# First search over eight tiles, flag count ahead of the second adjacency products, one folded masked maximum

## What was changed

It does three things. The first part of step 0 becomes 8 tiles instead of 7, and its search runs after the maxima of those 8 tiles, not between later ones. In step 1 the first flag count stands ahead of the second adjacency products on TensorE, and these products are put between the first kept tiles, with ScalarE's and GpSimd's lists in the same order; the inversion of the row sums stands between the two halves of the pick. `read_cut` takes flag, hidden maximum and ties in one maximum over a tile `rest`, and leaves the count of equals out in step 0.

```diff
 STEPS_OF_CUT = (3, 5)
 RETRY = 8
 PADS = 8
-PARTS = (((0, 7), (7, T)), ((0, 6), (6, T)))
+PARTS = (((0, 8), (8, T)), ((0, 6), (6, T)))
 SUMS = 4
 
 EXACT = 32
...
         segs = [sb(f"seg{n}", [P, max(b - a for a, b in PARTS[n]), 1 + WINDOW[n]]) for n in range(STEPS)]
         prefix_flat = sb("prefix", [P, max((b - a) * (1 + WINDOW[n]) for n in range(STEPS) for a, b in PARTS[n])])
         done = sb("done", [P, T, top_w])
+        rest = sb("rest", [P, T, top_w + 2])
+        hidden = rest[:, :, top_w]
         work = sb("work", [P, T, top_w])
         first8 = sb("first8", [P, T, 8])
         equals = sb("equals", [P, T, 8])
...
                 logits(0, i)
                 for k in range(2 * i - 2, min(2 * i, T)):
                     u1_products(k)
-            first_tiles(0)
-            pe.wait_ge(s_ac, BANK_TILES[0][1])
+            count_opens(0, 0)
+            kept_transposed(0, 0)
+            kept_transposed(0, 1)
+            attention(0, 0)
+            kept_transposed(0, 2)
+            attention(0, 1)
+            kept_transposed(0, 3)
+            attention(0, 2)
+            kept_transposed(0, 4)
+            attention(0, 3)
+            kept_transposed(0, 5)
+            attention(0, 4)
+            attention(0, 5)
+            count_opens(0, 1)
+            kept_transposed(0, 6)
             transposed(a1, "ax", 0)
-            kept_transposed(0, 6)
-            attention(0, 5)
             kept_transposed(0, 7)
             attention(0, 6)
             kept_transposed(0, 8)
             attention(0, 7)
             kept_transposed(0, 9)
             attention(0, 8)
-            pe.wait_ge(s_ac, BANK_TILES[1][1])
-            transposed(a1, "ax", 1)
             kept_transposed(0, 10)
             attention(0, 9)
+            transposed(a1, "ax", 1)
             attention(0, 10)
             queries(1, 0)
             queries(1, 1)
-            pe.wait_ge(s_ac, T)
             transposed(a1, "ax", 2)
             queries(1, 2)
 
...
             pe.wait_ge(s_rc[0], T)
             for i in range(T):
                 u2_products(i)
-            for i in range(T):
+            count_opens(1, 0)
+            for i in range(3):
+                adj_product(1, i)
+            kept_transposed(1, 0)
+            kept_transposed(1, 1)
+            attention(1, 0)
+            adj_product(1, 3)
+            kept_transposed(1, 2)
+            attention(1, 1)
+            adj_product(1, 4)
+            kept_transposed(1, 3)
+            attention(1, 2)
+            adj_product(1, 5)
+            adj_product(1, 6)
+            attention(1, 3)
+            for i in range(7, T):
                 adj_product(1, i)
             nc.tensor.drain().then_inc(s_y, HELD)
-            first_tiles(1)
+            count_opens(1, 1)
+            kept_transposed(1, 4)
+            kept_transposed(1, 5)
+            attention(1, 4)
             for i in range(6, T):
                 kept_transposed(1, i)
                 attention(1, i - 1)
             attention(1, T - 1)
-            pe.wait_ge(s_part, 3 * T)
+            pe.wait_ge(s_part, len(part_turn))
 
             for c in range(NB + 1):
                 if c < NB:
...
                 row_mass(i)
                 update(i, i + 1, above)
 
-            def read_cut(t, n, w, values, lowest, kept_equal, is_open, kept_mass):
-
-                cuts, works = done[:, t, 0:w], work[:, t, 0:w]
-                flat_sums = prefix_flat[:, 0:n * (w + 1)]
-                sums = flat_sums.rearrange("p (t j) -> p t j", t=n)
+            def read_cut(n, at, size, values, lowest, mass_to, flag_to, count_to):
+
+                w = values.shape[2] - 1
+                cuts, works, others = done[:, at, 0:w], work[:, at, 0:w], rest[:, at, top_w - w:top_w]
+                flat_sums = prefix_flat[:, 0:size * (w + 1)]
+                sums = flat_sums.rearrange("p (t j) -> p t j", t=size)
                 prefix = sums[:, :, 0:w]
-                aim = target[:, t].unsqueeze(2).broadcast_to([P, n, w])
-                V.tensor_tensor_scan(flat_sums, segs[w > 8][:, 0:n, :].rearrange("p t j -> p (t j)"), values.rearrange("p t j -> p (t j)"), 0.0, ALU.mult, ALU.add)
+                aim = target[:, at].unsqueeze(2).broadcast_to([P, size, w])
+                V.tensor_tensor_scan(flat_sums, segs[w > 8][:, 0:size, :].rearrange("p t j -> p (t j)"), values.rearrange("p t j -> p (t j)"), 0.0, ALU.mult, ALU.add)
                 settle()
                 V.tensor_tensor(cuts, prefix, aim, ALU.is_ge)
                 V.tensor_tensor(works, prefix, aim, ALU.is_lt)
                 settle()
                 V.tensor_tensor(prefix, works, sums[:, :, 1:w + 1], ALU.mult)
-                V.tensor_scalar(is_open, cuts[:, :, w - 1], -1.0, 1.0, ALU.mult, ALU.add)
+                V.tensor_scalar(rest[:, at, top_w + 1], cuts[:, :, w - 1], -8.0, 8.0, ALU.mult, ALU.add)
+                if n == 0:
+                    V.tensor_tensor(others, cuts, values[:, :, 1:w + 1], ALU.mult)
                 settle()
                 V.scalar_tensor_tensor(out=works, in0=cuts, scalar=4.0, in1=values[:, :, 1:w + 1], op0=ALU.mult, op1=ALU.add)
-                V.tensor_reduce(kept_mass, prefix, axis=AX.X, op=ALU.max)
+                V.tensor_reduce(mass_to, prefix, axis=AX.X, op=ALU.max)
+                V.tensor_reduce(flag_to, rest[:, at, top_w - w:] if n == 0 else rest[:, at, top_w:top_w + 2], axis=AX.X, op=ALU.max)
                 settle()
                 V.tensor_reduce(lowest, works, axis=AX.X, op=ALU.min)
                 settle()
-                V.tensor_tensor(prefix, works, lowest.unsqueeze(2).broadcast_to([P, n, w]), ALU.is_equal)
-                settle()
-                V.tensor_reduce(kept_equal, prefix, axis=AX.X, op=ALU.add)
-
-            def find_ties(t, w, values, lowest, tied):
-
-                settle()
-                V.tensor_tensor(work[:, t, 0:w], done[:, t, 0:w], values[:, :, 1:w + 1], ALU.mult)
-                settle()
-                V.tensor_reduce(mass[:, t], work[:, t, 0:w], axis=AX.X, op=ALU.max)
-                settle()
-                V.tensor_tensor(tied, mass[:, t], lowest, ALU.is_ge)
+                if n == 0:
+                    return V.tensor_tensor(flag_to, flag_to, lowest, ALU.is_ge)
+                V.tensor_tensor(flag_to, flag_to, lowest, ALU.is_ge)
+                V.tensor_tensor(prefix, works, lowest.unsqueeze(2).broadcast_to([P, size, w]), ALU.is_equal)
+                settle()
+                V.tensor_reduce(count_to, prefix, axis=AX.X, op=ALU.add)
+                settle()
+                return V.scalar_tensor_tensor(out=flag_to, in0=count_to, scalar=8.0, in1=flag_to, op0=ALU.is_gt, op1=ALU.max)
 
             def list_equals(t, n):
 
...
                 V.copy_predicated(above[:, t], yes[:, t], mass[:, t])
                 settle()
 
-            def pick(n, part):
+            def pick_first(n, part):
                 a, b = PARTS[n][part]
                 cands, win = 8 * CHUNKS[n], wins[n]
                 for i in range(a, b):
...
                 for i in range(a, b):
                     V.max(win[:, i, 1:9], picked(i - a, n))
                 settle()
-                if WINDOW[n] > 8:
-                    for i in range(a, b):
-                        V.match_replace(out=picked(i - a, n), in_to_replace=win[:, i, 1:9], in_values=picked(i - a, n), imm_value=0.0)
-                    settle()
-                    for i in range(a, b):
-                        V.max(win[:, i, 9:17], picked(i - a, n))
-                    settle()
+
+            def pick_second(n, part):
+                a, b = PARTS[n][part]
+                win = wins[n]
+                for i in range(a, b):
+                    V.match_replace(out=picked(i - a, n), in_to_replace=win[:, i, 1:9], in_values=picked(i - a, n), imm_value=0.0)
+                settle()
+                for i in range(a, b):
+                    V.max(win[:, i, 9:17], picked(i - a, n))
+                settle()
 
             def find_cut(n, part):
                 a, b = PARTS[n][part]
-                t, tiles, win = slice(a, b), b - a, wins[n][:, a:b, :]
-                read_cut(t, tiles, WINDOW[n], win, cut[:, t], count[:, t], flags[:, t], kept[:, t])
-                if n == 0:
-                    find_ties(t, WINDOW[n], win, cut[:, t], lo[:, t])
-                settle()
-                V.tensor_tensor(mass[:, t], hidden[:, t], cut[:, t], ALU.is_ge)
+                t = slice(a, b)
+                read_cut(n, t, b - a, wins[n][:, a:b, :], cut[:, t], kept[:, t], flags[:, t], count[:, t]).then_inc(s_flag, 1)
                 if n == 1:
-                    V.tensor_scalar(lo[:, t], count[:, t], 8.0, None, ALU.is_gt)
-                settle()
-                V.tensor_tensor(flags[:, t], flags[:, t], mass[:, t], ALU.max)
-                settle()
-                V.tensor_tensor(flags[:, t], flags[:, t], lo[:, t], ALU.max).then_inc(s_flag, 1)
-                if n == 1:
```

(156 more changed lines are left out.)

## The computation

```python
def _top_p_attention(X, W1, W2, W3):
    q = X @ W1.T @ W2.T
    k = X @ W3.T
    probs = jax.nn.softmax(q @ k.T, axis=-1)
    idx = jnp.argsort(-probs, axis=-1)
    sp = jnp.take_along_axis(probs, idx, axis=-1)
    cs = jnp.cumsum(sp, axis=-1)
    keep_sorted = cs - sp < 0.9
    mask = jnp.zeros(probs.shape, dtype=bool).at[rows, idx].set(keep_sorted)
    A = probs * mask
    return A / jnp.maximum(A.sum(-1, keepdims=True), 1e-12)
R = S + jnp.eye(N)
R = R / R.sum(-1, keepdims=True)
Xf = Xa = X
for n in range(2):
    A = _top_p_attention(Xa, W1, W2, W3)
    Xf = R @ Xf
    Xa = A @ Xa
    Z = Z + Xf @ U1[n].T + Xa @ U2[n].T
h = layernorm(X + Z)
...
# x = x + h; then x + experts(layernorm(x)), top 2 of 64 experts, 128 -> 256 -> 128
```

## The kernel as it stood

| | us |
|---|---|
| time, median of 3 runs | 565.37 |
| lowest and highest | 564.39, 567.27 |
| the profiled execution's own time | 566.26 |
| its span in the profile | 564.6 |
| TensorE busy | 335.6 |
| VectorE busy | 327.5 |
| ScalarE busy | 146.0 |
| GpSimd busy | 77.1 |

### One profiled run, no edit

One profiled execution on the slowest core, in us unless ns is written; L12 is line 12 of the kernel. 1 busy time (PEld: TensorE's weight loads), 2 busy tenths in 40 slices (PEclk: granted clock), 3 DMA queues, 4 the chain that ended last, 5 costly groups with the idle time before them and its releaser, 6 DMA issues. The chain is left out here.

```text
span 564.6 us, 7150 instructions
## 1 busy us (share of the span) xinstructions
PE 335.6 (59%) x2092; PEld 276.0 (49%) x2092; DVE 327.5 (58%) x1547; ACT 146.0 (26%) x349; POOL 77.1 (14%) x103
## 2 busy tenths in 40 slices
PE   1895429998994663299057049631252699999000
PEld 1452119994762452199057049631141489898000
DVE  4567967706989999900499989367620433232121
ACT  2363303542341123121022023310000035555000
POOL 0030000000000000621001001000375001110572
PEclk9998758999997885599678568855655779999555
DMA  9930000000000000000950000000033918922222
GB/s 304 411 134 2 1 2 2 3 1 0 2 1 2 1 1 1 1 1 1 348 225 0 1 2 1 7 0 2 15 101 99 181 73 288 303 77 55 58 52 69
DMA packets 18983, 39.86 MB, mean 71 GB/s; under 512 B 1784, under 2 KB 13318, under 8 KB 16888
## 3 DMA queue, kind: packets, MB, share of 16 engines
q1 hardware_dynamic: 10040, 29.95, 14.4%
q0 software_dynamic: 2304, 5.92, 3.6%
q10 hardware_dynamic: 6592, 3.46, 3.2%
HBM read 31.01 MB, written 8.43 MB: 70 GB/s over the span
## 5 line engine op out<-in xcount | busy, mean ns | idle before, releaser
L1012 DVE MAX8 cand<-psum 128x8 f32<-128x25 f32 (+3 forms) x715 | 79.1, 191 | 9.7 <-PE psum L447 9.1
L447 PE MATMUL psum<-t_a,t_q 128*128 128x512 f32 x132 | 61.8, 612 | 24.6 <-ACT probs L654 24.2
L482 PE MATMUL psum<-cs,probs 128*128 128x128 f32 (+1 forms) x242 | 37.3, 315 | 37.7 <-DVE probs L1112 27.4
L469 PEld LDWEIGHTS psum<-g,adj 128*128 128x128 f32 (+3 forms) x484 | 56.8, 191 | 2.7 <-issue 1.3
L469 PE MATMUL psum<-g,adj 128*128 128x129 f32 (+6 forms) x484 | 56.8, 277 | 0.0
L793 ACT ACTIVATE adj<-psum,probs 128x96 f32<-128x96 f32 x128 | 36.6, 337 | 69.7 <-PE psum L617 68.9
L654 ACT ACTIVATE probs<-psum,negmax 128x1354 f32<-128x1354 f32 x22 | 30.6, 1390 | 92.0 <-DVE negmax L1014 91.9
L447 PEld LDWEIGHTS psum<-t_a,t_q 128*128 128x128 f32 x132 | 26.0, 208 | 55.4 <-issue 35.7
L482 PEld LDWEIGHTS psum<-cs,probs 128*128 128x128 f32 (+1 forms) x242 | 32.5, 162 | 39.2 <-DVE probs L1112 28.0
L697 ACT ACTIVATE p_t<-psum 128x1280 f32<-128x1280 f32 x22 | 27.2, 1238 | 81.1 <-PE psum L482 81.1
L1031 DVE SCALAR_TENSOR_TENSOR t_a<-cand,mid 128x432 bf16<-128x432 f32 (+1 forms) x88 | 41.9, 538 | 0.7
(11 more groups left out here) (186 smaller groups left out, 461.8 us busy)
## 6 DMA issues: line engine op xcount, KB each, us to landing
adj<-in_ew SPq DMA_DIRECT2D x14, 1024.0 KB, 7.6
adj<-in_adj_t SPq DMA_DIRECT2D x1, 6770.0 KB
slot_x<-p_t SPq DMA_DIRECT2D x1, 3072.0 KB, 31.8
probs<-slot_x ACTq DMA_DIRECT2D x4, 768.0 KB, 11.0
p_t<-in_ew SPq DMA_DIRECT2D x2, 1024.0 KB, 6.2
slot_y<-t_a POOLq DMA_DIRECT2D x4, 384.0 KB, 4.2
slot_y<-t_q POOLq DMA_DIRECT2D x4, 384.0 KB, 5.6
g<-in_x SPq DMA_DIRECT2D x1, 704.0 KB, 4.8
```

The source lines that it names most:

```text
L447: last = nc.tensor.matmul(ob[:, c0:c0 + w], t_q[:, i * P:(i + 1) * P], t_a[:, c0:c0 + w], start=True, stop=True)
L469: last = nc.tensor.matmul(ob[0:m, 0:D + 1 - n], adj[0:rows(c), c, i * P:i * P + m], v[0:rows(c), c, :], start=(c == 0), stop=(c == T - 1))
L482: last = nc.tensor.transpose(ob[0:rows(c), c * P:(c + 1) * P], probs[:, i, c * P:c * P + rows(c)], ident)
L1012: V.max(cand[:, i, 8 * c:8 * c + 8], ob[:, c * width:(N if c == last else (c + 1) * width)])
```

## A guess before measuring

It took VectorE, idle 27.40 us behind the products, to bound step 1, and the masks' start to decide step 0. Sum: 27.3 + 1 + 2 - 2 + 6 = 34.3 us off 565.4, or 531 us, range 523 to 541.

## On the chip

Change in run time: -4.5%.

| | before | after |
|---|---|---|
| time, median, us | 566.32 (4 runs) | 540.53 (4 runs) |
| lowest and highest | 564.39, 567.73 | 539.27, 541.67 |
| ratio, 95% interval | | 0.9546 (0.9506 to 0.9586) |
| the profiled execution's own time | 566.26 | 539.27 |
| its span | 564.6 | 537.3 |

What follows compares the result with a forecast made beforehand.

Steps and rivals of the forecast that it cites:

- The early count: Step 1: with the count ahead of the products, flags are read at about 241.6 instead of 268.93, taking 27.3 us off.
- The products fit into TensorE's gaps: Step 1: TensorE does the products while VectorE masks and searches the second part; gaps of 16 and 17 us hold most.
- The rival: Step 1: TensorE's fixed order becomes the bound, 27 us of products return after the last mask, about 569 us; slower: 0.02.
- The weight loads, taken as a wash: Step 1: loads start some 25 us later, meeting the second settling instead of the first (idle 6.37 us); no net change.
- Two flag operations fewer: Step 1: two flag operations fewer on the path in each part give 1 us.
- GpSimd's multiply away from the scan: Step 1: row sums inverted 7 us earlier take GpSimd's big multiply away from the 2.75 us scan, giving 2 us.
- VectorE's work beside GpSimd's additions: Step 1: GpSimd's 22 small additions now run beside VectorE's searches, a cost of 2 us.
- TensorE starts about 6 us earlier and ends so: Step 0: masks start without waiting for maxima, bracket, bisection, equal counts and ties, so TensorE starts and ends 6 us earlier.
- And ends so: Step 0: TensorE's earlier start of about 6 us carries through to an equally earlier end.
- The second mask follows the first at once: Step 0: the second mask comes directly after the first, part of the 6 us gain; no separate size given.

## Review

### Why the prediction was right in direction and in step 1, and wrong in step 0

The prediction was 531 us (523 to 541), 34.3 us less than before; measured were 540.53 us, 25.8 us less. The main cause of the gain is as predicted, one step failed, and another was too small. That the time lies inside the range, by 0.5 us, is owed in part to luck: the step that failed missed by 10 us, and the one that was too small gave 2.7 us back.

- **The early count, 27.3 us.** The step: VectorE waits 27.40 us for a flag count that stands behind the second adjacency products in TensorE's list, and this wait falls away. Right, and it is the main cause of the measured outcome. Two kernels with all products in one block, that differ only in the place of the count, took 568.94 us (count behind the block, VectorE waits 26.27 us) and 537.37 us (count ahead of it): 31.6 us. The wait is 26.2 us of that (the count is read at 267.12 and 240.94 us), and 5.2 us are stalls of VectorE that are longer when the weight loads run beside them. The first of the two has all the rest of the change and is no faster than the kernel before (ratio 1.0037).
- **The products fit into TensorE's gaps.** Right. TensorE was done with them at 292.95 us, 2.02 us before it could count the second flags. The rival, that the products come back behind the last mask and the time is 569 us, did not happen (531 with 27 and 7 us added would also be 565 us, not 569). It does not even need the products between the tiles: in one block directly behind the count they let the kernel take 537.37 us, 3.2 us less.
- **The weight loads, taken as a wash.** Right for this order. A settling is what VectorE does behind the count: it branches on the flags, and stands idle until the first operation behind the branches. The first settling idles 4.33 us instead of 6.37 us, the second 4.49 us instead of 1.89 us. But the block's result shows what this wash hides: with all products in one block behind the count, the loads fall between the two settlings, and these idle 4.49 us and 1.87 us.
- **Two flag operations fewer, 1 us.** Right for the first part of step 1: from the end of the scan to the finished flags it is 3.22 us instead of 6.77 us, and 2.61 us of the difference belong to the comparison of the next point; 0.9 us are left. In the second part nothing is left (3.02 us against 3.06 us, with an idle of 0.44 us as the loads start). No run puts these operations back alone.
- **GpSimd's multiply away from the scan, 2 us.** Mechanism right, size too small. The scan fell from 2.75 us to 0.63 us and the comparison behind it, which I had left out, from 2.90 us to 0.29 us: 4.7 us. The earlier inversion also ends the products ahead of the count earlier: with the inversion put back alone VectorE waited 0.71 us for the count, and the kernel took 545.04 us, 4.5 us more.
- **VectorE's work beside GpSimd's additions, -2 us.** Right within what can be read. From the first count's read to the end of the last mask VectorE took 81.6 us before (268.93 to 350.56) and 83.7 us after (240.29 to 323.98); 0.6 us of the 2.1 us are settlings and 0.5 us an idle ahead of a mark, about 1 us is left. That this is the additions' share is not shown by a run.
- **Step 0, "TensorE starts about 6 us earlier and ends so".** This is the step that failed. The flags were ready 7.05 us earlier, as counted, but the last attention of step 0 ended 4.0 us later, 10 us away from the forecast. I looked for what VectorE no longer has to do ahead of the masks, and not at where the count stands in TensorE's list. It stands behind the logits of the last tile; these need a PSUM bank that the exponentials of tile 8 free; and the maxima of tile 8 had just been moved behind the search. In place of the gain stood a wait of 6.61 us of VectorE before it could read the count. With that one count moved ahead of those logits, and nothing else, the kernel took 534.57 us, 6.0 us less. With step 0's old order instead it took 535.89 us, 4.6 us less.
- **"And ends so", part of the same step.** An earlier start of TensorE did not end as much earlier. With the count moved ahead of those logits the second kept tile started at 81.89 us, 2.44 us earlier than in the kernel before (84.33 us), but the last attention ended at 126.51 us, 0.95 us earlier. The 22 matmuls behind that tile took 4.37 us instead of 3.00 us: the granted clock stood at 0.50 of full speed (1.2 GHz) until about 87.9 us, and in the kernel before until about 87.5 us. The forecast counted TensorE's work at one speed. Of the 10 us, 4.9 us thus go with the count's place (131.42 to 126.51 us), 1.4 us with the clock, and 1.2 to 1.7 us with the next point; some 2 us stay open.
- **"The second mask follows the first at once", part of the same step.** The mask did follow (it was ready at 84.33 us), but the transposition of that tile started at 88.37 us. ScalarE's timeline of the changed kernel shows what came between:

```profile
86.74 1.39 ACT L687 ACTIVATE probs<-psum,negmax 128x1354 f32<-128x1354 f32 x1 [7.76 <-DVE negmax L1045]
88.03 0.19 ACT L687 ACTIVATION_READ_ACCUMULATOR probs<-psum,negmax 128x1 f32 x1
```

The transposition writes the bank that holds the logits of the last tile, and these are read until 88.2 us. TensorE's row names the mask as releaser, which had been ready for 4.0 us, so it was the other wait. With the last tile's maxima moved ahead of the second mask (on top of the earlier count) the transposition started 0.84 us earlier, although its mask came 3 us later, and the kernel took 533.52 us instead of 534.57 us; the intervals of these two overlap, so what it is worth in time stays open.

Step 0's miss of 10 us, less the 2.7 us by which the scan's term was too small, makes about 7 of the 8.5 us between 34.3 and 25.8 us. What is left, about 1 us, is within the spread of the runs. The two traces add up in the same way: up to the end of step 0's last attention the changed kernel is 4.0 us slower, from there to the end of step 1's last attention it takes 203.6 us instead of 234.2 us, 30.5 us less where 28.3 us were counted, and behind that it is 0.7 us faster. That makes the 27.3 us between the spans (564.6 and 537.3 us); the medians lie 25.8 us apart, as the traced execution was the fastest of the changed kernel.

### What to carry to other kernels

A small operation that another engine waits for (here a count of flags, 0.2 us) is as late as everything that stands ahead of it in its engine's list: move it ahead of all that does not feed it, and check what each operation ahead of it waits for in the new order, buffers that come free included. Work that nobody waits for can then follow in one block; dividing it up is worth a test, not an assumption. When a search is moved ahead of other work of its engine, follow that other work's consumers too: what is postponed may hold a bank that the gain runs through. And when TensorE has idled, price its first work at the granted clock that the rows show there: an earlier start may be spent at the lower clock.

### What the runs showed of the hardware

- Two operations of VectorE with two inputs took about as long as the GpSimd operations that they met: the scan of 102 elements took 2.75 us beside GpSimd's multiply of 2.54 us and 0.63 us without it, the comparison behind it 2.90 us beside an addition of 2.94 us and 0.29 us without it. Beside the same multiply VectorE's MATCH_REPLACE8, whose eight values a row of its own loads first, kept its 0.59 us. The Trainium skill, "SBUF — State Buffer", section "Who interferes with whom", says that a VectorE instruction with two SBUF inputs contends with a GpSimd instruction that reads SBUF, and that one with a single SBUF input, outside the modes that use both ports, does not; the traces agree.
- The idle time between the test of the flags and the work behind the branches was longer where the weight loads ran. For the settling of six tiles it was 4.32 to 4.53 us in six traces without weight loads and 6.37 and 7.15 us in the two with them (DMA at 415 to 421 GB/s); for five tiles 1.87 to 1.89 us in three traces without and 4.49 to 4.71 us in five with them. The Trainium skill, "Runtime: NRT & Kernel Launch", section "Instruction fetch mechanics", says that a taken branch out of the fetched window waits for a DMA of its target. That the stall grows with DMA traffic fits this; no run here shows the fetch itself.
- TensorE's granted clock in step 0 stood at 0.50 of full speed (1.2 GHz) at the second kept tile and rose at about 87.5, 88.5 and 87.9 us in three kernels whose second kept tile started at 84.33, 83.19 and 81.89 us, after idle times of 0.81, 0.81 and 4.10 us. The 22 matmuls behind that tile took 3.00, 4.01 and 4.37 us.
